# One more wait on GpSimd: the last add of tile 0's expert outputs comes after tile 1's route

## The chip, the cores and the metric

The kernel runs on one Trainium2 chip, on all 8 of its cores, each of which computes one image of the batch. The time is the device time of the slowest core in microseconds, as the median of several executions.

## What is computed

The input holds 8 images of 64 channels and 16x16 pixels. Two layers follow one another, each with a residual connection: a deformable convolution over the channel-normalized image, and a mixture of 16 experts over the normalized tokens, of which each token takes the best two. Only the second matters here:

```
logits = t @ gate_w + gate_b                   # per token: 16 numbers
probs = softmax(logits); top_probs, top_idx = top_k(probs, 2)
dispatch = sum(one_hot(top_idx) * top_probs / sum(top_probs))
h1 = t @ w1[e]; h2 = t @ w2[e]                 # every expert e, 64 -> 128
expert_out[e] = (silu(h1) * h2) @ w3[e]        # 128 -> 64
x = t_residual + sum over e of expert_out[e] * dispatch[e]
```

All 16 experts are computed for all tokens, and `dispatch` (zero but for two experts of a token) weighs them.

## The kernel before

A core's 256 tokens are two tiles of 128, with a token on each partition. The program is written engine by engine, each with its own list of instructions in a fixed order, and the engines meet only in semaphores: an instruction counts one up when it is done, and another engine waits for a value. The change is in the last stage, the experts.

`EXPERT_STEPS` cuts this stage into nine steps, numbered q from 0: steps 0 to 3 are the four quads of experts of tile 0, steps 4 to 6 three quads of tile 1, and steps 7 and 8 its last four experts in two pairs. A step goes through four engines. TensorE multiplies the tokens by both weights (`hidden`, line 1063), ScalarE takes `silu` of the first product (line 899), VectorE multiplies this by the second product, which it reads from PSUM (`hid`, line 688), TensorE multiplies that by the output weights (`expert_out`, line 1078), and VectorE scales the result by `disp` (line 701; for steps 6 to 8 it scales and sums expert by expert, lines 713 and 719). TensorE's order is `hidden(q)`, then `expert_out(q - 1)`, so it works one step ahead.

A quad's scaled outputs go to `total` for the first quad of a tile and to one of two `scaled` buffers for others. GpSimd adds the latter to `total` (`add_scaled`, line 407): step 1, 2 and 3 for tile 0 and step 5 for tile 1. It also adds the residual (line 416) and folds the four sums of `total` into one by two adds (`sum_total`, lines 421 and 423). For tile 0 this is the result, which SP stores (line 324). For tile 1 it is `base`, which VectorE adds to its own partial sums (`merge_base`, line 726) ahead of the last two steps' scaling; then come the last sum (line 731) and the second store.

The weights `disp` of a tile come from its route, eleven steps on VectorE (`route`, lines 607 to 636) that work on at most 16 numbers a partition: the logits, the best eight and their places, the difference `gdif` of the best two, then (after GpSimd's power, `gate_exp`, line 388) `gden`, its reciprocal, the second share `gp` as a product (line 628, two inputs in SBUF), two `hotp` (line 632) and their sum `disp` (line 636). Each counts `s_route[j]` up by one, so that `ROUTE["disp"]` is the count of a complete route. The second half of tile 1's route lies on VectorE between the scale of step 3 and the `hid` of step 5; GpSimd's add of step 3 is released by the same scale, and its order from there is `add_scaled(3)`, `sum_total(0)`, `add_residual(1)`, `add_scaled(5)`, `sum_total(1)`.

Of the kernel before, what the change touches and what calls it, by code (L numbers as in the profile page):

```python
# [93 lines left out]
ROUTE = Steps("logit", "max", "gdif", "index", "indexf", "den", "p0", "p1", "hotp0", "hotp1", "disp")  # L94


def block_kernel(nc, x_tokens, w_pos, w_xl, positions, small, w_out, gate, gate_bias, w1, w2, w3, out):
    with ExitStack() as ctx:
        def sb(name, shape, dt=F32):
            return ctx.enter_context(nc.sbuf_tensor(name, shape, dt))  # L100

        def sem(name):
            return ctx.enter_context(nc.semaphore(name))
# [71 lines left out]
        disp = sb("disp", [P, TILES, E])  # L175
# [82 lines left out]
        s_route = [sem(f"s_route{j}") for j in range(TILES)]  # L258
# [42 lines left out]
        def expert_reads(steps):  # L301

            return sum(1 if q in WHOLE[j] else n for q, (j, _, n) in enumerate(EXPERT_STEPS[:steps]))
# [24 lines left out]
        def _(pool):  # L328
# [73 lines left out]
            def add_scaled(q):  # L402

                j = EXPERT_STEPS[q][0]
                pool.wait_ge(s_acc, expert_reads(q + 1))
                pool.wait_ge(s_total, {1: 0, 2: 2, 3: 3, 5: 5}[q])
                nc.gpsimd.tensor_tensor(total[:, j], total[:, j], scaled[q % 2][:], ALU.add).then_inc(s_total, 1)  # L407

            def add_residual(j):
# [17 lines left out]
            gate_exp(0)  # L427
            token_deviation(1)
            add_scaled(1)
            add_residual(0)  # L430
            add_scaled(2)
            gate_exp(1)
            add_scaled(3)
            sum_total(0)
            add_residual(1)
# [737 lines left out]
```

## Time and profile before

| | |
|---|---|
| median of 3 runs | 58.01 us (58.0 to 58.13) |
| the profiled execution | 57.98 us |
| its span, slowest core | 56.2 us (cores 55.4 to 56.2) |
| TensorE busy | 49.7 us, 88% of the span |
| VectorE busy | 42.7 us, 76% |
| ScalarE busy | 29.8 us, 53% |
| GpSimd busy | 24.7 us, 44% |

Times in the trace are counted from the start of a core's span. A busy share is a mean over stages with different limits; the stage of the experts, from about 36 us on, is to be read by itself. The span runs from the first to the last instruction of a core, and the device time holds some time around it. A line of the instructions in order of time gives the start, the length, the engine, the line of the program and the tiles written and read; instructions of an engine overlap a little, as one starts while the one before it drains. Matrix products show up with more instructions than the program has, since one in float32 takes several.

### The profile page before, as it was taken

What the parts mean: (1) busy time and instruction counts of PE and PEld (TensorE: products, weight loads), DVE (VectorE), ACT (ScalarE), POOL (GpSimd) and SP (SyncE); (2) the same over time, 40 slices, a digit from 0 to 9 for tenths busy, and PEclk for the clock granted to TensorE, in tenths of its full rate; (3) what the DMA queues carried; (4) which work ended last, traced back from release to release, by engine and by line L of the source; (5) the groups of instructions that cost most, each with busy time, mean ns of one, the idle gap of its engine ahead of it and who ended that gap; (6) DMA issues with size and microseconds to landing.
All of it is one profiled execution on the core that took longest, in us unless ns stands there. A gap on an engine that the chain in (4) does not pass through costs nothing.

```text
span 56.2 us, 2069 instructions; the slowest of 8 cores (55.4 to 56.2 us)
## 1 busy us (share of the span) xinstructions
PE 49.7 (88%) x808; PEld 42.1 (75%) x808; DVE 42.7 (76%) x152; ACT 29.8 (53%) x68; POOL 24.7 (44%) x41
## 2 busy tenths in 40 slices
PE   2999999977979999999999998999999999799500
PEld 1678599845968888989898986997888988578300
DVE  3844769998999899995726287689978899996860
ACT  0440403899999999974998173148042244213200
POOL 4349002939999287699100030003030784628100
PEclk9999999999999999999999999999999999999985
DMA  0594308999930000000000000000000000010001
GB/s 0 107 121 103 127 0 192 251 210 187 315 96 12 12 0 0 0 0 0 17 0 0 0 12 0 0 0 0 12 0 0 0 12 6 0 23 0 0 6 23
DMA packets 1554, 2.59 MB, mean 46 GB/s; under 512 B 772, under 2 KB 1160, under 8 KB 1416
## 3 DMA queue, kind: packets, MB, share of 16 engines
q1 hardware_dynamic: 1248, 2.07, 15.6%
q10 hardware_dynamic: 296, 0.39, 4.6%
q8 instruction: 6, 0.10, 0.7%
q14 instruction: 4, 0.03, 0.2%
HBM read 2.39 MB, written 0.07 MB: 44 GB/s over the span
## 4 chain that ended last, share of the span: by engine, by line
PE 63%; DVE 18%; ACT 9%; issue 5%; DVEq 0%
PE banks L999 18%; PE banks L980 12%; PE banks L1063 12%; PE banks L915 8%; PE banks L1078 5%; ACT silu L899 3%; PE banks L1033 3%; DVE samp L573 2%; ACT wgt_t L805 2%; PE banks L942 2%; DVE partial L719 1%; DVE hid L688 1%; DVE hrow L494 1%; ACT hcol L840 1%; DVE wcount L486 1%
## 5 line engine op out<-in xcount | busy, mean ns | idle before, releaser
L573 DVE COPY_PREDICATED samp<-beyond,banks 128x128 f32<-128x128 uint32 x36 | 10.7, 301 | 3.5 <-ACT samp L797 2.6
L999 PE MATMUL banks<-win,wgt_t 128*64 128x80 f32 x288 | 11.9, 236 | 0.3 <-ACT wgt_t L805 0.3
L999 PEld LDWEIGHTS banks<-win,wgt_t 128*64 128x64 f32 x288 | 10.5, 137 | 1.9 <-issue 1.2
L980 PE MATMUL banks<-ident,wgt 128*128 128x128 f32 x72 | 10.0, 280 | 0.7 <-DVE wgt L286 0.3
L286 POOL TENSOR_TENSOR wgt<-wrow,hcol 128x1024 f32<-128x1024 f32 x5 | 9.6, 1931 | 2.2 <-DVE banks L518 1.3
L805 ACT ACTIVATE wgt_t<-banks 128x512 f32<-128x512 f32 x18 | 9.8, 588 | 1.2 <-PE banks L980 1.2
L899 ACT ACTIVATE silu<-banks 128x512 f32<-128x512 f32 (+1 forms) x9 | 5.0, 550 | 10.3 <-PE banks L1063 10.3
L1063 PE MATMUL banks<-y_ch,w12s 64*128 64x128 f32 x128 | 9.4, 284 | 0.0
L980 PEld LDWEIGHTS banks<-ident,wgt 128*128 128x128 f32 x72 | 7.7, 141 | 2.0 <-DVE wgt L286 0.8
L1063 PEld LDWEIGHTS banks<-y_ch,w12s 64*128 64x128 f32 x128 | 7.9, 187 | 0.4
L915 PE MATMUL banks<-warm 128*128 128x256 bf16 x30 | 6.3, 381 | 1.1 <-DVE warm L441 1.1
L1078 PE MATMUL banks<-w3s,hid 128*64 128x64 f32 x128 | 5.7, 229 | 1.1 <-DVE hid L688 1.1
L688 DVE TENSOR_TENSOR hid<-silu,banks 128x512 f32<-128x512 f32 (+1 forms) x9 | 5.6, 623 | 1.1 <-ACT silu L899 1.0
L361 POOL TENSOR_TENSOR hcol<-px,cst 128x384 f32<-128x384 f32 (+1 forms) x5 | 4.3, 884 | 4.9 <-DVE px L557 3.9
L1078 PEld LDWEIGHTS banks<-w3s,hid 128*64 128x64 f32 x128 | 4.5, 137 | 2.3 <-DVE hid L688 1.6
L915 PEld LDWEIGHTS banks<-warm 128*128 128x128 bf16 x30 | 3.8, 134 | 2.5 <-DVE warm L441 1.1
L286 DVE TENSOR_TENSOR wgt<-banks,hcol 128x512 f32<-128x512 f32 (+1 forms) x6 | 5.0, 863 | 0.1
L382 POOL TENSOR_TENSOR rstd<-var_eps,minus_half 128x1 f32<-128x1 f32 x2 | 1.1, 550 | 8.9 <-DVE var_eps L593 8.9
L832 ACT ACTIVATE hcol<-hcol 128x384 f32<-128x384 f32 (+2 forms) x6 | 3.1, 520 | 2.6 <-DVE hcol L555 2.6
L407 POOL TENSOR_TENSOR total<-total,scaled 128x256 f32<-128x256 f32 x4 | 2.9, 728 | 3.1 <-DVE scaled L701 3.1
L797 ACT ACTIVATE samp<-banks 128x128 f32<-128x128 f32 x9 | 2.5, 276 | 2.9 <-PE banks L999 2.8
L840 ACT ACTIVATE hcol<-hcol 128x384 f32<-128x384 f32 (+2 forms) x6 | 3.1, 522 | 0.1
(106 smaller groups left out, 62.4 us busy)
## 6 DMA issues: line engine op xcount, KB each, us to landing
w12s<-in_w SPq DMA_DIRECT2D x2, 512.0 KB, 6.6
w3s<-in_w SPq DMA_DIRECT2D x1, 512.0 KB, 9.2
wxl<-in_w_xl ACTq DMA_DIRECT2D x1, 360.0 KB, 5.2
wp<-in_w_pos SPq DMA_DIRECT2D x1, 180.0 KB, 4.0
wo<-in_w_out SPq DMA_DIRECT2D x1, 160.0 KB, 7.3
x_tok<-in_x SPq DMA_DIRECT2D x1, 64.0 KB, 2.0
out_tokens<-result SPq DMA_DIRECT2D x2, 32.0 KB, 1.5
cst<-in_small ACTq DMA_DIRECT2D x1, 20.0 KB, 2.2
```

Of the source, the lines that this page charges most:

```text
L286: return eng.tensor_tensor(wgt[n % WGT_BUFS][:, lo:hi], row_factors(units[0], units[-1] + 1).unsqueeze(3).broadcast_to(shape), hcol[:, s, ...
L361: nc.gpsimd.tensor_tensor(hcol[:, SAMPLES * j + lo:SAMPLES * j + hi, :], px[:, j, lo:hi].unsqueeze(2).broadcast_to(shape), col_no.unsqueez ...
L573: nc.vector.copy_predicated(samp[:, 2 * n:2 * n + 2].rearrange("p u g c -> p (u g) c"), past[:, 2 * G * n:2 * G * (n + 1), v - 1].unsqueez ...
L688: nc.vector.tensor_tensor(hid[q % 2][:, 0:width], silu[q % 2][:, 0:width], banks[:, H2_BANK + q % 2, 0:width], ALU.mult).then_inc(s_hid, 1)
L805: nc.scalar.activation(wgt_t[u % EVAC_BUFS][:], banks[:, TR_BANK + u % 2, :] .rearrange("p (a t) -> p a t", a=PAIRS), ACT.Copy).then_inc(s ...
L840: nc.scalar.activation(cols, cols, ACT.Relu, bias=1.0, scale=-1.0).then_inc(s_hcol, 1)
L899: nc.scalar.activation(silu[q % 2][:, 0:width], banks[:, H1_BANK + q % 2, 0:width], ACT.Silu).then_inc(s_silu, 1)
L915: nc.tensor.matmul(banks[:, MM_BANK, 0:2 * P], warm[:, 0:P], warm[:, 0:2 * P], start=True, stop=True)
L980: last = nc.tensor.transpose(banks[:, TR_BANK + u % 2, P * a:P * (a + 1)], wgt[n % WGT_BUFS][:, g:g + 2].rearrange("p g r w -> p (g r w)") ...
L999: last = nc.tensor.matmul(slots[half, :, 0:CW], wgt_t[u % EVAC_BUFS][:, a, half], win[:, a], start=True, stop=True)
L1063: last = nc.tensor.matmul(banks[:, bank + q % 2, P * i:P * (i + 1)], w12[rows, first + i, :], y_ch[rows, j], start=True, stop=True)
L1078: last = nc.tensor.matmul(banks[half, EO_BANK + q % 2, C * i:C * (i + 1)], hid[q % 2][:, tokens], w3s[:, first + i, :], start=True, stop=True)
```

## The change

Ahead of its add of step 3, GpSimd waits for one thing more: that the route of tile 1 is complete. Nothing else is changed.

```
                 j = EXPERT_STEPS[q][0]
                 pool.wait_ge(s_acc, expert_reads(q + 1))
                 pool.wait_ge(s_total, {1: 0, 2: 2, 3: 3, 5: 5}[q])
+                if q == 3:
+                    pool.wait_ge(s_route[1], ROUTE["disp"])
                 nc.gpsimd.tensor_tensor(total[:, j], total[:, j], scaled[q % 2][:], ALU.add).then_inc(s_total, 1)
```

## Rows read from the trace of the kernel before

**Rows 1.** Spans of the cores: the slowest, with its granted TensorE clock.

```profile
core 7: 56.2 us, clock 1.000
```

**Rows 2.** The chain that ended last: start, us on the chain, what.

```profile
47.35 0.53 DVE gp L628
...
52.81 0.23 DVE partial L726
```

**Rows 3.** VectorE in order of time, tile 0's route: start us, us, engine, line.

```profile
38.87 0.15 DVE L622 TENSOR_SCALAR gden<-gexp 128x1 f32<-128x1 f32 x1
...
39.95 0.68 DVE L688 TENSOR_TENSOR hid<-silu,banks 128x512 f32<-128x512 f32 x1
```

**Rows 4.** VectorE in order of time, tile 1's route and the steps after it.

```profile
46.97 0.14 DVE L622 TENSOR_SCALAR gden<-gexp 128x1 f32<-128x1 f32 x1
...
48.00 0.43 DVE L632 TENSOR_SCALAR hotp<-cst,top_nof,gp 128x16 f32<-128x16 f32 x1
48.47 0.17 DVE L636 TENSOR_TENSOR disp<-hotp 128x16 f32<-128x16 f32 x1
48.56 0.68 DVE L688 TENSOR_TENSOR hid<-silu,banks 128x512 f32<-128x512 f32 x1
49.16 0.42 DVE L701 TENSOR_TENSOR total<-banks,disp 128x256 f32<-128x256 f32 x1
49.49 0.68 DVE L688 TENSOR_TENSOR hid<-silu,banks 128x512 f32<-128x512 f32 x1
50.08 0.42 DVE L701 TENSOR_TENSOR scaled<-banks,disp 128x256 f32<-128x256 f32 x1
51.09 0.42 DVE L688 TENSOR_TENSOR hid<-silu,banks 128x256 f32<-128x256 f32 x1 [0.58 <-ACT silu L899]
...
52.34 0.42 DVE L688 TENSOR_TENSOR hid<-silu,banks 128x256 f32<-128x256 f32 x1
```

**Rows 5.** Lines 628, 632 and 616: shortest, median and longest ns, starts.

```profile
L628 DVE TENSOR_TENSOR gp<-gexp,gp x2: 159/346/533, 39.3 to 47.3; 128x1 f32<-128x1 f32 x2
L632 DVE TENSOR_SCALAR hotp<-cst,top_nof,gp x4: 282/292/431, 39.3 to 48.0; 128x16 f32<-128x16 f32 x4
L616 DVE TENSOR_TENSOR gdif<-top x2: 159/328/497, 37.8 to 45.1; 128x1 f32<-128x1 f32 x2
```

**Rows 6.** GpSimd in order of time from 44.88 us to its last instruction.

```profile
44.88 0.73 POOL L407 TENSOR_TENSOR total<-total,scaled 128x256 f32<-128x256 f32 x1 [0.24 <-DVE scaled L701]
...
47.13 0.73 POOL L407 TENSOR_TENSOR total<-total,scaled 128x256 f32<-128x256 f32 x1 [0.88 <-DVE scaled L701]
47.94 0.46 POOL L421 TENSOR_TENSOR pair_sum<-total 128x128 f32<-128x128 f32 x1
48.48 0.34 POOL L423 TENSOR_TENSOR result<-pair_sum 128x64 f32<-128x64 f32 x1
49.72 0.32 POOL L416 TENSOR_TENSOR total<-total,x 128x64 f32<-128x64 f32 x1 [0.89 <-DVE total L701]
50.58 0.73 POOL L407 TENSOR_TENSOR total<-total,scaled 128x256 f32<-128x256 f32 x1 [0.55 <-DVE scaled L701]
...
51.92 0.32 POOL L423 TENSOR_TENSOR base<-pair_sum 128x64 f32<-128x64 f32 x1
```

**Rows 7.** TensorE in order of time: products of steps 5 to 7.

```profile
47.60 1.16 PE L1063 MATMUL banks<-y_ch,w12s 64*128 64x128 f32 x16
49.29 0.69 PE L1078 MATMUL banks<-w3s,hid 128*64 128x64 f32 x16 [0.53 <-DVE hid L688]
49.91 0.72 PE L1063 MATMUL banks<-y_ch,w12s 64*128 64x128 f32 x8
50.55 0.69 PE L1078 MATMUL banks<-w3s,hid 128*64 128x64 f32 x16
```

**Rows 8.** ScalarE in order of time: the `silu` of step 6.

```profile
48.81 0.60 ACT L899 ACTIVATE silu<-banks 128x512 f32<-128x512 f32 x1 [1.11 <-PE banks L1063]
```

**Rows 9.** DMA issues: queue, transfers, KB each, us to landing.

```profile
out_tokens<-result SPq DMA_DIRECT2D x2, 32.0 KB, 1.5
```

More of the change, by code:

```diff
@@ L406, in add_scaled @@
                 pool.wait_ge(s_total, {1: 0, 2: 2, 3: 3, 5: 5}[q])
+                if q == 3:
+                    pool.wait_ge(s_route[1], ROUTE["disp"])
                 nc.gpsimd.tensor_tensor(total[:, j], total[:, j], scaled[q % 2][:], ALU.add).then_inc(s_total, 1)
```

## The prediction

> **What bounds the kernel now.** I read the profile in this order: spans of the cores, the chain that ended last, then VectorE, GpSimd, TensorE and ScalarE in order of time over the last ten microseconds. All eight cores run the same program and the time is that of the slowest; core 7 has the longest at 56.2 us [rows 1], so every clock time below is core 7's, counted from its span's start. The profiled execution took 57.98 us, 1.78 us more than that span, and the median of the three runs is 58.01 us. I keep the 1.78 us fixed.
>
> The chain of waits is to be read for what stands on it in the last stage, where tile 1's experts run: `gp` at 47.35 us, a product of 128x1 numbers, is a link of 0.53 us, and `partial` at 52.81 us (line 726, the merge with `base`) is near the end [rows 2]. From the merge to the end of the span nothing but VectorE and the store of tile 1 follows, which the change leaves alone. So the question is by how much the merge at 52.81 us moves, and the whole gain has to come through the link at 47.35 us.
>
> **Why that link is long.** Tile 0 runs the same steps with GpSimd idle: from the start of `gden` at 38.87 us to the start of the next `hid` at 39.95 us it is 1.08 us [rows 3]. Tile 1 takes from 46.97 to 48.56 us, 1.59 us [rows 4]. The difference, 0.51 us, is the pool on which the change can draw. Two instructions carry it. The two `gp` products of line 628 took 159 and 533 ns, which is 0.37 us more in tile 1; of the four `hotp` the longest took 431 against a median of 292 ns, 0.14 us more [rows 5]. GpSimd's add of tile 0's last quad runs from 47.13 to 47.86 us and its `pair_sum` from 47.94 to 48.40 us [rows 6]. The long `gp` ends at 47.35 + 0.53 = 47.88 us, and the long `hotp` at 48.00 + 0.43 = 48.43 us [rows 2, 4]: each ends some 0.02 to 0.03 us after the GpSimd instruction beside it. A third case fits: `gdif`, two SBUF inputs too, took 159 ns in tile 0 and 497 ns in tile 1, where it stood beside the add that began at 44.88 us [rows 5, 6]. So I read it as VectorE being held until GpSimd's instruction ends, not as VectorE being slow.
>
> **The added wait.** It does nothing to the data and costs GpSimd no instruction that counts as busy. The trace of before shows no such wait. The nearest is the wait of the last such add for line 701: that scale ends at 50.08 + 0.42 = 50.50 us and the add starts at 50.58 us [rows 4, 6], 0.08 us later, and I price the new wake-up at that. Its other end is zero, if the add starts as `disp` ends; GpSimd has nothing else to do in that time, so neither end reaches the sum. With the add out of the way the route takes tile 0's time: `hid` for step 5 (tile 1's second quad) starts at 46.97 + 1.08 = 48.05 us, 0.51 us earlier. `disp` starts 0.09 us ahead of that `hid`, as at 48.47 against 48.56 us, and lasts 0.17 us [rows 4]: 47.96 to 48.13 us. GpSimd's add then starts at 48.21 us instead of 47.13 us.
>
> **What the earlier `hid` is worth.** VectorE's `hid` of step 5 lasts 0.68 us and now ends at 48.73 us. TensorE takes up its output product 0.05 us after (48.56 + 0.68 = 49.24 to 49.29 us) [rows 4, 7], so at 48.78 us. TensorE is free by then: the first products of step 6 run from 47.60 us for 1.16 us [rows 7], to 48.76 us. The hidden products of step 7 follow 0.62 us later (49.29 to 49.91), at 49.40 us, and TensorE is free for the next output product 0.64 us after that (49.91 to 50.55) [rows 7], at 50.04 us.
>
> Here a second limit takes over. That output product (step 6) needs `hid` of step 6, and this needs `silu` of step 6, which runs from 48.81 to 49.41 us on ScalarE [rows 8] and comes from products that start at 47.60 us and don't move. So this `hid` starts at 49.44 us rather than 49.49 us, only 0.05 us earlier, ends at 50.12 us, and the output product starts at 50.17 us with the same 0.05 us. Before it started at 50.55 us [rows 7]. **The gain left is 50.55 - 50.17 = 0.38 us** of the 0.51.
>
> From there the steps keep their distances. `hid` of step 8 started 1.79 us after that product (50.55 to 52.34 us) [rows 4, 7]: 51.96 us. VectorE must be free for that: `hid` of step 7 started 1.18 us after its first products (49.91 to 51.09), so 50.58 us, and between it and the `hid` of step 8 there were 1.25 us at most of VectorE's own work, which ends by 51.83 us. The merge follows `hid` of step 8 by 0.47 us (52.34 to 52.81): 52.43 us, if GpSimd's `base` is there.
>
> **What is queued behind the wait.** Everything GpSimd has left: `sum_total(0)` with its two adds, the residual add of tile 1, the last add of scaled outputs, and the two adds that make `base`. On them hang three others. First, SP's store of tile 0, after `sum_total(0)`: 48.21 + 0.81 (47.13 to 47.94) + 0.54 (47.94 to 48.48) + 0.34 = 49.90 us instead of 48.82 [rows 6]. It is 32 KB with 1.5 us to landing [rows 9], over by about 51.5 us; the store of tile 1 comes more than 2 us later, so this delay of 1.08 us costs nothing. Second, VectorE's scale of step 5 writes a buffer that the moved add reads: the add ends at 48.94 us, the scale comes 0.59 us after `hid` of step 6 (49.49 to 50.08) [rows 4], at 50.03 us. It is covered by 1.09 us. Third, the merge. The residual add starts at 49.90 + 0.08 = 49.98 us (before 49.72) and ends at 50.30 us; the scale of tile 1's first quad that it also needs (0.60 us after `hid` of step 5) ends at 48.65 + 0.42 = 49.07 us. The last add could then start at 50.38 us, but the scale of step 5 ends only at 50.45 us, so it starts at 50.53 us, and `base` ends 1.66 us later (50.58 to 51.92 + 0.32 = 52.24) [rows 6], at 52.19 us. The merge is ready at 52.43 us: 0.24 us of cover, less the wake-up (0.08 us by the same price) leaves 0.16 us.
>
> **Does the moved add hold other work?** The add and the sums now lie beside `hid` and the scales of steps 4 to 6. Each of those reads one operand from PSUM. `hid` of step 7 (128x256) took 0.42 us at 51.09 us beside the add that ran from 50.58 to 51.31 us, and 0.42 us at 52.34 us with GpSimd done [rows 4, 6]. I take zero; the bound above is the 0.37 us that `gp` lost, for each instruction so held.
> The Trainium skill, "SBUF — State Buffer", section "Who interferes with whom", speaks against moving GpSimd work blindly: VectorE and GpSimd share a port pair as an exclusive lock, and the second to start is blocked in full, though a VectorE instruction with at most one SBUF input, outside the two-port modes, does not take part. By its first half the moved add could hold the next `hid`; by its second it can't, and the sum stays; the pair of 0.42 us agrees with the second half.
>
> **The sum.** 57.98 - 0.38 = 57.60 us for the profiled execution; the median lay 0.03 us above it, so 57.63 us.
>
> **Rivals.**
> 1. *No change.* `gp` and `hotp` are long for a reason of their own and stay so. Then `disp` ends at 48.64 us, the add starts at 48.72 us, and GpSimd's line behind it (0.81 + 0.54 + 0.42 + 0.40 + 1.66 = 3.83 us to the end of `base`) ends at 52.55 us, still ahead of 52.81 us. 58.01 us. Against it: three instructions end with, or are long beside, a GpSimd instruction, and their twins in tile 0 are short. For it: one trace, and starts and ends on GpSimd are rough.
> 2. *Part of the gain.* `base` becomes the last to arrive, since its cover is only 0.16 us: a slip of 0.25 to 0.37 us somewhere in GpSimd's 3.83 us gives back 0.09 to 0.21 us. 57.72 to 57.84 us.
> 3. *Slower.* The moved add and `hid` exclude each other after all. `hid` of step 5 starts first (48.05 us), the scale behind it ends at 49.07 us, and the add starts only then: `base` at 49.07 + 3.83 = 52.90 us, the merge at 52.98 us, 0.17 us late; if the sums in turn wait for `hid` and scale of step 6 (`hid` held to the add's end at 49.80 us and over at 50.48 us, the scale at 50.81 us), `base` comes at 50.81 + 0.54 + 0.42 + 0.40 + 1.66 = 53.83 us and the merge 1.10 us late. 58.18 to 59.1 us. It decides from an add that starts after 52.73 - 3.83 = 48.90 us, 0.69 us behind the forecast. Against it stand the two equal `hid`.
> 4. *All of it.* If step 6's `silu` didn't bind, the 0.51 us would pass through: 57.50 us.
>
> **How the numbers follow.** Forecast 0.72, with 57.50 (case 4, 0.02 of this) to 57.72 us; part of the gain 0.12; no change 0.11; slower 0.05. A measurement of this kernel tells a change from none at about 0.3%, 0.17 us, so at 57.84 us: forecast and case 2 are faster, 0.84; same 0.11; slower 0.05. The range takes in the first two, 57.50 to 57.84 us, and leaves 0.16 out.
>
> **What would show it.** Right: `gp` of tile 1 near 0.16 us and both `hotp` near 0.29; the add starting some 0.08 us behind `disp`; TensorE's idle time before step 5's output product down from 0.53 to under 0.15 us; `hid` of step 6 released by `silu`; the merge near 52.43 us with `base` done before it. Wrong: `gp` still long (case 1), the merge released by GpSimd (case 2), or `hid` longer than 0.69 us or the add longer than 0.73 us where they overlap (case 3).

## The result, and the profile after

The changed kernel takes 57.79 us as the median of 8 runs, the kernel before 58.11 us of 8: 0.32 us less, a ratio of 0.9949 with a 95% interval of 0.9931 to 0.9967. In a second comparison (`e7_change_again`, below) it was 57.75 against 58.07 us, 0.9940 [0.9924, 0.9955]. The forecast was 0.38 us less, which is a ratio of 0.9935. As a time it was 57.63 us, counted from the earlier median of 58.01 us; of the 0.16 us that the measured 57.79 us lies above it, 0.10 us is the median of the kernel before, which came out higher in this comparison, and 0.06 us the smaller gain. One execution each of e3 and e9 below took 62.8 us, with some cores at a granted clock of about 0.84, and the ratios leave these two out.

The profiled execution of the changed kernel is the longest of the eight, 58.06 us, with a span of 56.3 us on core 2. That is no contradiction: the cores of one execution reach tile 1's `gden` at different times (46.25 to 46.97 us in the kernel before, 46.27 to 47.45 us in the changed one), and the longest core of this execution was late there already. What the change does is therefore read from `gden` on. VectorE in order of time, changed kernel, core 2 (lines are two higher than in [rows 4]):

```profile
47.45 0.14 DVE L624 TENSOR_SCALAR gden<-gexp 128x1 f32<-128x1 f32 x1
...
47.83 0.16 DVE L630 TENSOR_TENSOR gp<-gexp,gp 128x1 f32<-128x1 f32 x1
47.91 0.49 DVE L634 TENSOR_SCALAR hotp<-cst,top_nof,gp 128x16 f32<-128x16 f32 x2
48.43 0.17 DVE L638 TENSOR_TENSOR disp<-hotp 128x16 f32<-128x16 f32 x1
48.52 0.68 DVE L690 TENSOR_TENSOR hid<-silu,banks 128x512 f32<-128x512 f32 x1
49.12 0.42 DVE L703 TENSOR_TENSOR total<-banks,disp 128x256 f32<-128x256 f32 x1
49.92 0.69 DVE L690 TENSOR_TENSOR hid<-silu,banks 128x512 f32<-128x512 f32 x1 [0.39 <-ACT silu L901]
50.53 0.42 DVE L703 TENSOR_TENSOR scaled<-banks,disp 128x256 f32<-128x256 f32 x1
...
52.46 0.42 DVE L690 TENSOR_TENSOR hid<-silu,banks 128x256 f32<-128x256 f32 x1 [0.20 <-ACT silu L901]
52.92 0.23 DVE L728 TENSOR_TENSOR partial<-partial,base 128x64 f32<-128x64 f32 x1
```

`gp` is down from 0.53 to 0.16 us and the two `hotp` to 0.49 us together; from `gden` to the `hid` of step 5 it is 1.07 us (1.59 in [rows 4]). The `hid` of step 6 now waits 0.39 us for `silu`. From `gden` to the merge it is 5.47 us, where [rows 2, 4] give 52.81 - 46.97 = 5.84 us. On the eight cores that distance was 5.83 or 5.84 us before and is 5.46 or 5.47 us after: each core gains 0.37 us, which lies inside the interval of the measured times (0.19 to 0.40 us). TensorE and ScalarE of the same core in order of time:

```profile
48.09 1.16 PE L1065 MATMUL banks<-y_ch,w12s 64*128 64x128 f32 x16
...
49.26 0.69 PE L1080 MATMUL banks<-w3s,hid 128*64 128x64 f32 x16
49.29 0.60 ACT L901 ACTIVATE silu<-banks 128x512 f32<-128x512 f32 x1 [1.11 <-PE banks L1065]
...
49.87 0.71 PE L1065 MATMUL banks<-y_ch,w12s 64*128 64x128 f32 x8
...
50.67 0.69 PE L1080 MATMUL banks<-w3s,hid 128*64 128x64 f32 x16
```

TensorE's idle time of 0.53 us ahead of step 5's output product [rows 7] is gone: the products of step 6 end at 48.09 + 1.16 = 49.25 us and it goes on at 49.26 us. In its place there is a gap of 0.09 us before step 6's output product (49.87 + 0.71 = 50.58 to 50.67 us). GpSimd of the same core:

```profile
49.12 0.73 POOL L409 TENSOR_TENSOR total<-total,scaled 128x256 f32<-128x256 f32 x1 [2.38 <-DVE disp L638]
49.94 0.47 POOL L423 TENSOR_TENSOR pair_sum<-total 128x128 f32<-128x128 f32 x1
50.48 0.32 POOL L425 TENSOR_TENSOR result<-pair_sum 128x64 f32<-128x64 f32 x1
50.76 0.32 POOL L418 TENSOR_TENSOR total<-total,x 128x64 f32<-128x64 f32 x1
51.23 0.73 POOL L409 TENSOR_TENSOR total<-total,scaled 128x256 f32<-128x256 f32 x1
52.03 0.46 POOL L423 TENSOR_TENSOR pair_sum<-total 128x128 f32<-128x128 f32 x1
52.57 0.32 POOL L425 TENSOR_TENSOR base<-pair_sum 128x64 f32<-128x64 f32 x1
```

Here one thing is not as forecast. `disp` ends at 48.43 + 0.17 = 48.60 us, and the add starts at 49.12 us, 0.52 us later instead of 0.08 us; on all eight cores it starts 0.69 to 0.70 us after the start of `disp`. From there GpSimd works without a pause of more than 0.15 us, `base` ends at 52.89 us, and the merge starts at 52.92 us. The chain that ended last shows it too (start, us, what):

```profile
48.43 0.19 DVE disp L638
48.62 0.02 issue
48.64 0.04 POOLq L408
48.68 0.44 issue
49.12 0.74 POOL total L409
...
51.12 0.02 POOLq L406
51.13 0.09 issue
51.23 0.74 POOL total L409
...
52.92 0.24 DVE partial L728
```

`POOLq L408` is the wait for the route. It is an instruction of its own on GpSimd's sequencer, and 0.44 us pass between its end and the add. From `disp` on the chain now runs through GpSimd and no more through ScalarE and TensorE. A merge released by GpSimd is the prediction's own sign for its case 2, part of the gain; but `hid` of step 8 ends at 52.46 + 0.42 = 52.88 us, at the same time as `base`, so it cost 0.01 us at most (5.47 us against the 5.46 us of the forecast).

### The profile page after: what moved, and what is told of

Its sections match the earlier page's. It is cut to its first block, busy times and chain, and to the rows that moved or that the text cites. A ratio compares the mean times of both kernels' runs of the same rounds, so it can differ in the third digit from the quotient of the medians.

```text
span 56.3 us, 2069 instructions; the slowest of 8 cores (55.1 to 56.3 us)
## 1 busy us (share of the span) xinstructions
PE 49.9 (89%) x808; PEld 42.0 (75%) x808; DVE 42.4 (75%) x152; ACT 29.8 (53%) x68; POOL 24.7 (44%) x41
## 3 DMA queue, kind: packets, MB, share of 16 engines
HBM read 2.39 MB, written 0.07 MB: 44 GB/s over the span
## 4 chain that ended last, share of the span: by engine, by line
PE 50%; DVE 16%; issue 11%; ACT 9%; POOL 8%; POOLq 1%; DVEq 0%
PE banks L1001 18%; PE banks L982 12%; PE banks L1065 9%; POOL total L409 3%; PE banks L1035 3%; PE banks L1080 2%; ACT silu L901 2%; DVE samp L575 2%; ACT wgt_t L807 2%; POOL pair_sum L423 2%; PE banks L944 2%; DVE partial L721 1%; POOL rstd L349 1%; PE banks L924 1%; DVE hrow L496 1%
## 5 line engine op out<-in xcount | busy, mean ns | idle before, releaser
L834 ACT ACTIVATE hcol<-hcol 128x384 f32<-128x384 f32 (+2 forms) x6 | 3.1, 520 | 2.6 <-DVE hcol L557 2.6
L388 POOL TENSOR_TENSOR gexp<-euler,gdif 128x1 f32<-128x1 f32 x2 | 1.1, 550 | 4.8 <-DVE gdif L618 4.7
```

## The experiments

Three things were to be settled: that GpSimd's instruction holds VectorE's, which limit keeps 0.13 of the route's 0.51 us, and where the late start comes from and what it costs. The table gives, for core 2 of each kernel, the length of `gp`, then starts in us after the start of tile 1's `gden` (the end for `base`), then the median against that of the kernel before in the same comparison, and the ratio with its interval.

| kernel | `gp` | `hid` 5 | add | output product 6 | `hid` 8 | `base` ends | merge | us, before | ratio |
|---|---|---|---|---|---|---|---|---|---|
| before | 0.53 | 1.58 | 0.16 | 3.57 | 5.37 | 5.26 | 5.83 | | |
| changed | 0.16 | 1.07 | 1.67 | 3.22 | 5.01 | 5.44 | 5.47 | 57.79, 58.11 | 0.9949 [0.9931, 0.9967] |
| e1 | 0.16 | 1.07 | 1.23 | 3.22 | 5.01 | 5.23 | 5.47 | 57.67, 58.12 | 0.9925 [0.9910, 0.9940] |
| e2 | 0.16 | 1.06 | 2.16 | 3.21 | 5.00 | 5.91 | 5.94 | 58.13, 58.12 | 1.0009 [0.9996, 1.0022] |
| e3 | 0.16 | 1.50 | 0.62 | 3.49 | 5.29 | 5.23 | 5.75 | 57.98, 58.12 | 0.9976 [0.9965, 0.9988] |
| e4 | 0.53 | 0.83 | 0.16 | 3.44 | 5.24 | 5.46 | 5.70 | 57.99, 58.12 | 0.9975 [0.9960, 0.9991] |
| e5 | 0.53 | 1.59 | 0.17 | 3.59 | 5.38 | 5.27 | 5.84 | 58.08, 58.07 | 0.9998 [0.9986, 1.0010] |
| e6 | 0.16 | 1.07 | 1.23 | 3.07 | 4.86 | 4.98 | 5.32 | 57.47, 58.07 | 0.9902 [0.9884, 0.9920] |
| e7 (changed) | 0.16 | 1.06 | 1.67 | 3.21 | 5.00 | 5.43 | 5.47 | 57.75, 58.07 | 0.9940 [0.9924, 0.9955] |
| e8 (as e1) | 0.16 | 1.07 | 1.23 | 3.21 | 5.01 | 5.24 | 5.47 | 57.72, 58.07 | 0.9931 [0.9914, 0.9949] |
| e9 | 0.16 | 1.06 | 1.64 | 3.21 | 5.00 | 5.39 | 5.46 | 57.64, 58.12 | 0.9917 [0.9884, 0.9949] |
| e10 | 0.16 | 1.07 | 1.67 | 3.21 | 5.00 | 5.42 | 5.46 | 57.59, 58.12 | one run |

**e1: the same waits in another order.** Against the changed kernel:

```
+                if q == 3:
+                    pool.wait_ge(s_route[1], ROUTE["disp"])
                 pool.wait_ge(s_acc, expert_reads(q + 1))
                 pool.wait_ge(s_total, {1: 0, 2: 2, 3: 3, 5: 5}[q])
-                if q == 3:
-                    pool.wait_ge(s_route[1], ROUTE["disp"])
```

> The changed kernel with the wait for the route written ahead of the two others, so that it is the one that the add itself carries and the two others go into a separate wait ahead of it. In the changed kernel the add began 0.52 us after disp ended, on every core. Theory A (the late start is the price of a wait that comes last in a separate instruction): the add begins about 0.08 us after disp, 1.23 us after the start of tile 1's gden instead of 1.67 us. Theory B (the add can't begin while the hid of step 5 streams on VectorE, which takes 0.60 us): the add still begins 0.5 us after disp, together with the scale of step 4. In both the merge stays 5.46 us after gden, since hid of step 8 releases it, and the time is that of the change, about 0.35 us below the kernel before; by A base then ends about 0.2 us ahead of the merge instead of 0.03 us.

VectorE and GpSimd in order of time, core 2:

```profile
47.24 0.17 DVE L638 TENSOR_TENSOR disp<-hotp 128x16 f32<-128x16 f32 x1
47.33 0.68 DVE L690 TENSOR_TENSOR hid<-silu,banks 128x512 f32<-128x512 f32 x1
...
47.49 0.73 POOL L409 TENSOR_TENSOR total<-total,scaled 128x256 f32<-128x256 f32 x1 [1.94 <-DVE disp L638]
...
49.83 0.73 POOL L409 TENSOR_TENSOR total<-total,scaled 128x256 f32<-128x256 f32 x1 [0.40 <-DVE scaled L703]
...
51.17 0.32 POOL L425 TENSOR_TENSOR base<-pair_sum 128x64 f32<-128x64 f32 x1
...
51.73 0.23 DVE L728 TENSOR_TENSOR partial<-partial,base 128x64 f32<-128x64 f32 x1
```

The add starts 0.08 us after `disp` ends (47.41 to 47.49 us). Theory A holds and B falls: the `hid` is in flight from 47.33 to 48.01 us while the add starts, and both have their usual lengths, 0.68 and 0.73 us. `base` ends 0.24 us ahead of the merge instead of 0.03, and the merge stays at 5.47 us: the late start had used up the cover and cost nothing beyond it.

**e7 and e8: the change and e1 side by side.** No edit beyond those above.

> The changed kernel once more, beside the one with its wait written first. Theory: the late start of the add (0.52 us after disp) only uses up the cover of base, and the merge comes 5.46 us after gden in both: 0.37 us below before, no difference between the two that a measurement can tell. Rival: the late start costs time, some 0.1 us, and this one lies that much above the other.

> The changed kernel with the wait for the route written first, beside the changed kernel on the same chip. Theory: merge 5.46 us after gden, time equal to the changed kernel's within 0.05 us, 0.37 us below before. Rival: about 0.1 us below the changed kernel.

57.75 and 57.72 us against 58.07: 0.03 us apart, with intervals that overlap for the most part. The 0.12 us between the first measurements of the two (57.79 and 57.67 us) didn't come back. These times alone would leave the rival's 0.1 us open; the merge, at 5.46 or 5.47 us on every core of both, decides for the theory.

**e5: the added wait, already met.** Against the changed kernel:

```
-                    pool.wait_ge(s_route[1], ROUTE["disp"])
+                    pool.wait_ge(s_route[1], ROUTE["gdif"])
```

> The changed kernel, but the added wait is for gdif, a step of tile 1's route that is long done when the add comes up (GpSimd itself has waited for it one instruction earlier). It stands in the separate instruction, as in the changed kernel. Theory A (a late start comes from a separate wait that is the last to be met, not from there being one wait more): the add begins 0.08 us after the scale of step 3 as in the kernel before, 0.16 us after gden, gp takes 0.53 us, the merge comes 5.83 us after gden: no change, 58.1 us. Rival (any third wait costs 0.4 us on GpSimd): the add begins 0.6 us after gden, gp is short again, and the time lies 0.1 us or more below before.

The add starts 0.17 us after `gden`, `gp` is 0.53 us again, and the ratio is 0.9998 [0.9986, 1.0010]. One more wait, already met, costs nothing here; the gain is that of the later add.

**e9 and e10: which wait stands apart.** e9 leaves out the wait for the scale, which comes ahead of `disp` on VectorE anyway, so that the separate instruction holds the route's alone; e10 gives the add the wait for `total` and the separate instruction the two others. The waits of step 3 alone, those of the other steps left out:

```
e9:       pool.wait_ge(s_total, 3)
          pool.wait_ge(s_route[1], ROUTE["disp"])
e10:      pool.wait_ge(s_total, 3)
          pool.wait_ge(s_acc, expert_reads(q + 1))
          pool.wait_ge(s_route[1], ROUTE["disp"])
```

> The changed kernel with two waits at the add of step 3 instead of three: the one for scaled outputs is left out, since disp comes after that scale on VectorE anyway. The add itself carries the wait for total, and the wait for the route stands alone in the separate instruction ahead of it. In the kernel before, the residual add of tile 1 has its last wait in such an instruction with one condition and began 0.14 us after it was met. Theory A1 (it is a separate instruction with two conditions that lets go late): the add begins about 0.14 us after disp, 1.29 us after gden. Theory A2 (any separate wait that is met last costs this add 0.5 us): it begins 1.67 us after gden as in the changed kernel. The merge comes at 5.46 us in both and the time is that of the change, 57.75 us.

> The changed kernel with the three waits in another order: the add carries the one for total, and the separate instruction holds the waits for scaled outputs and for the route, the latter as the last to be met. Theories A1 and A2 both say that the add begins 1.67 us after gden as in the changed kernel; a start at 1.23 to 1.3 us would say that the wait for total in the separate instruction, not the place of the route's, was at fault.

The chain of e9, core 2, and its add:

```profile
47.72 0.02 POOLq L407
...
48.18 0.74 POOL total L411
```

The wait ends at 47.74 us and the add starts at 48.18 us: 0.44 us again, as in the changed kernel, and 1.64 us after `gden`. e10's add starts at 1.67 us. A2 holds for this add: it is late when the separate wait is met last, whatever else that instruction holds.

That it isn't so for every instruction shows in [rows 6]: the residual add at 49.72 us came 0.14 us after its scale ended (49.16 + 0.42 = 49.58 us [rows 4]), though that wait stands apart too. The size of the add isn't what sets the two apart. In the changed kernel the last add of scaled outputs, of 128x256 as well, has as its last wait the separate one for `total` (`POOLq L406` in the chain above), which the residual add before it counts up, and it starts 0.15 us after that ended (50.76 + 0.32 = 51.08 to 51.23 us). Nor does idle time alone: in e2 GpSimd had been idle for 2.88 us, and the add, which carries its last wait itself, started 0.08 us after its scale. What was not tried is a long idle time before a separate wait other than the route's: it was 2.36 to 2.39 us for the late adds, and from 0.35 to 1.11 us for the residual adds that began 0.14 or 0.15 us behind their scale (the kernel before, e3, e4, e5). The cause of the 0.44 us stays open.

**e3: the add beside the two `hotp`.** The edit of e1, but with the route's `gp` as the step to wait for; against the kernel before, with the two lines ahead of the other waits (the first, `if q == 3:`, left out here):

```
+                    pool.wait_ge(s_route[1], ROUTE["p1"])
```

> The changed kernel with the wait for the route's gp instead of its last step, written first: the add now begins beside the two hotp. gp starts 0.38 us after gden, ends at 0.54 us, and the add begins at about 0.62 us and lasts to 1.35 us. Theory (hotp too is held by GpSimd, as the hotp of 0.43 us beside pair_sum showed): gp takes 0.16 us, a hotp takes about 0.7 us instead of 0.29, hid of step 5 begins about 1.6 us after gden as in the kernel before, and the time is that of the kernel before, 58.1 us within 0.1. Rival 1 (only instructions with two inputs in SBUF are held): both hotp take 0.29 us and disp is the long one, to 1.35 us or so; hid at 1.45 us, time 0.1 to 0.15 us below before. Rival 2 (no holding; something else made gp long): everything short, hid of step 5 at 1.07 us, time as changed, 57.75 us.

VectorE, GpSimd and TensorE in order of time, core 2:

```profile
47.35 0.16 DVE L630 TENSOR_TENSOR gp<-gexp,gp 128x1 f32<-128x1 f32 x1
...
47.59 0.72 POOL L409 TENSOR_TENSOR total<-total,scaled 128x256 f32<-128x256 f32 x1 [1.33 <-DVE gp L630]
47.62 0.72 DVE L634 TENSOR_SCALAR hotp<-cst,top_nof,gp 128x16 f32<-128x16 f32 x1
...
48.38 0.17 DVE L638 TENSOR_TENSOR disp<-hotp 128x16 f32<-128x16 f32 x1
48.39 0.48 POOL L423 TENSOR_TENSOR pair_sum<-total 128x128 f32<-128x128 f32 x1
...
49.20 0.69 PE L1080 MATMUL banks<-w3s,hid 128*64 128x64 f32 x16 [0.44 <-DVE hid L690]
...
50.46 0.69 PE L1080 MATMUL banks<-w3s,hid 128*64 128x64 f32 x16
```

The add moved by 0.46 us against the kernel before, and the long instruction moved with it: `gp` is short, and the second `hotp` takes 0.72 us and ends at 48.34 us, 0.03 us after the add (47.59 + 0.72 = 48.31 us). This settles the first question: VectorE's instruction is held until GpSimd's ends, and a `tensor_scalar` from SBUF is held as well as a product of two SBUF inputs. It is the theory by the length of the `hotp` alone. The `hid` of step 5 came at 1.50 us, between the theory's 1.6 and rival 1's 1.45 us, and the time is 0.14 us below before, more than the theory's 0.1 us and inside rival 1's 0.1 to 0.15 us; but rival 1 had both `hotp` at 0.29 us and `disp` long, and `disp` took its usual 0.17 us. So not every instruction beside GpSimd's is held: `disp`, a sum of two SBUF inputs, started 0.01 us ahead of `pair_sum`. In the kernel before (core 7) the reciprocal, with one input, started at 47.15 us, 0.02 us behind the add, and took 0.16 us, as in tile 0.

**e4: `hid` of step 5 ahead of the two `hotp`, without the added wait.** Against the kernel before:

```
-            for step in route_steps[ROUTE["indexf"]:]:
+            for step in route_steps[ROUTE["indexf"]:ROUTE["p1"]]:
                 route(1, step)
             hidden(5)
+            for step in route_steps[ROUTE["p1"]:]:
+                route(1, step)
             scale_experts(4)
```

> The kernel before, without the added wait, but with VectorE's hid of step 5 taken between gp and the two hotp. gp stays long (0.53 us), hid of step 5 begins about 0.85 us after gden, earlier than in the changed kernel (1.07 us) and in the kernel before (1.59 us). Theory (silu of step 6 and TensorE's own work set the second limit): step 5's output product begins no earlier than in the changed kernel, 1.81 us after gden, hid of step 6 at 2.47 us, step 6's output product at 3.22 us, and the merge at 5.46 to 5.50 us: the time is that of the change, 0.33 to 0.38 us below before. Rival (every gain of that hid passes on): the merge at 5.84 - 0.74 = 5.1 us and 57.4 us.

VectorE, core 2:

```profile
46.46 0.14 DVE L622 TENSOR_SCALAR gden<-gexp 128x1 f32<-128x1 f32 x1
...
47.29 0.68 DVE L688 TENSOR_TENSOR hid<-silu,banks 128x512 f32<-128x512 f32 x1
47.89 0.63 DVE L632 TENSOR_SCALAR hotp<-cst,top_nof,gp 128x16 f32<-128x16 f32 x2
48.55 0.18 DVE L636 TENSOR_TENSOR disp<-hotp 128x16 f32<-128x16 f32 x1
48.83 0.42 DVE L701 TENSOR_TENSOR total<-banks,disp 128x256 f32<-128x256 f32 x1
49.17 0.68 DVE L688 TENSOR_TENSOR hid<-silu,banks 128x512 f32<-128x512 f32 x1
```

The rival falls: the `hid` of step 5 is 0.75 us earlier than before, and the merge gains only 0.13 us. The size that I had expected is wrong, however. The `hid` of step 6 came at 2.71 us and not at 2.47, because on VectorE the route's rest and the scale of step 4 now stand between the two. The merge followed it: 2.99 us later (2.71 to 5.70), as in the changed kernel (2.47 to 5.47, 3.00 us). Here the `hid` of step 6 is the gate, not that of step 5. In e3 it is the other way round: the `hid` of step 6 comes at 2.47 us, as in the changed kernel, but step 6's output product only at 3.49 us, when TensorE is free of step 5's output product (from 2.23 us) and of the block behind it. The later of the two decides when step 6's output product starts, and the merge follows that by 2.25 or 2.26 us in every kernel but e2. The change has both early; the order of e4 gives the second away.

**e6: first products of step 6 ahead of step 4's output product**, on top of e1 (its two lines left out here):

```
                 if q == 3:
                     y_transpose(1)
-                if q >= 1:
+                if q >= 1 and q != 5:
+                    if q == 6:
+                        expert_out(4)
                     expert_out(q - 1)
```

> The changed kernel with its wait written first, and TensorE takes the first products of step 6 ahead of the output product of step 4 instead of behind it. Theory (what is left of the route's gain is lost to the silu of step 6, which waits for those products): silu of step 6 begins about 1.22 us after gden instead of 1.84, hid of step 6 then follows the scale of step 4 at about 2.17 us instead of 2.47, step 6's output product begins at 3.06 us, now behind step 7's first products on TensorE, instead of 3.22, and the merge comes at 5.31 us instead of 5.46: about 0.15 us below the changed kernel, 57.55 us. Rival (TensorE is the bound all along): the output products pushed back delay the scale of step 4 and with it hid of step 6 to 2.47 us or later, and nothing is gained.

ScalarE, VectorE and TensorE in order of time, core 2:

```profile
47.85 0.60 ACT L901 ACTIVATE silu<-banks 128x512 f32<-128x512 f32 x1 [0.36 <-PE banks L1065]
...
48.48 0.42 DVE L703 TENSOR_TENSOR total<-banks,disp 128x256 f32<-128x256 f32 x1
...
48.82 0.68 DVE L690 TENSOR_TENSOR hid<-silu,banks 128x512 f32<-128x512 f32 x1
49.18 0.72 PE L1065 MATMUL banks<-y_ch,w12s 64*128 64x128 f32 x8
...
49.83 0.69 PE L1080 MATMUL banks<-w3s,hid 128*64 128x64 f32 x16
```

`silu` of step 6 starts 1.09 us after `gden` (46.76 us) instead of 1.84, and the `hid` of step 6 follows the scale at once, at 2.06 us instead of 2.47. The merge comes at 5.32 us, 0.15 us earlier, as expected; the time is 57.47 against 58.07 us, 0.9902 [0.9884, 0.9920]. That shows the second limit by taking it away, and it is the best of the kernels here: 0.60 us below before where the change had 0.32 in the same comparison. Of the 0.41 us by which that `hid` is earlier, step 6's output product gets 0.15: it now waits for TensorE itself, whose products of step 7 run ahead of it.

**e2: the add one `hid` and one scale later still.** Against the kernel before:

```
-                pool.wait_ge(s_acc, expert_reads(q + 1))
+                pool.wait_ge(s_acc, expert_reads(5 if q == 3 else q + 1))
```

> The kernel before, with GpSimd's add of step 3 released by the scale of step 4 instead of that of step 3: later than the route by one hid and one scale. Theory (the cover of GpSimd's line is used up in the changed kernel, so any further delay shows in full): the route is as short as in the changed kernel, the add begins 2.17 us after gden instead of 1.67 us, base ends at 5.94 us and the merge at 5.97 us after gden, against 5.84 in the kernel before and 5.46 in the changed one: slower than the kernel before by about 0.13 us, 58.2 us. Rival (base isn't near the bound): merge at 5.46 us, time as in the changed kernel, 57.75 us.

GpSimd and VectorE, core 2:

```profile
52.34 0.32 POOL L423 TENSOR_TENSOR base<-pair_sum 128x64 f32<-128x64 f32 x1
...
52.69 0.23 DVE L726 TENSOR_TENSOR partial<-partial,base 128x64 f32<-128x64 f32 x1 [0.52 <-POOL base L423]
```

The route is as short as in the changed kernel and the `hid` of step 8 as early (5.00 us), but VectorE idles 0.52 us until `base` is done. The add is 0.49 us later than in the changed kernel, and the merge 0.47 us: no cover is left. The whole gain is given back, 1.0009 [0.9996, 1.0022]; the 0.13 us of slowdown that the theory had was not seen in the time (58.13 against 58.12 us), though the interval reaches as far, and the merge is 0.11 us later than before.

## Why the prediction was right, and the step that missed

Against the start of `gden` the forecast stands as follows.

| step | forecast | changed kernel |
|---|---|---|
| `gp`, two `hotp` at tile 0's lengths | 0.16, 0.49 us | 0.16, 0.49 us |
| `hid` of step 5 | 1.08 us | 1.07 us |
| add of step 3 | 1.24 us | 1.67 us |
| `hid` of step 6, released by `silu` | 2.47 us | 2.47 us |
| output product of step 6 | 3.20 us | 3.22 us |
| `hid` of step 8 | 4.99 us | 5.01 us |
| `base` ends | 5.22 us | 5.44 us |
| merge | 5.46 us | 5.47 us |

*Why the link was long.* Right, and shown by e3: moving the add moves the long instruction.

*What the earlier `hid` is worth.* Right in size, 0.38 us forecast and 0.37 us on every core, and in cause: `silu` of step 6 keeps the rest. e6 shows it by moving that `silu`.

*The added wait.* This step missed. The nearest row, the last add behind its scale, priced the wake-up at 0.08 us with zero as the other end; it was 0.52 us, outside both ends. In that row the wait that came last was the one that the add carries; the added wait, written third, became part of a separate instruction (e1, e9). A row of the same engine and operation was not near enough: which of an instruction's waits is met last is part of the match. Nor would a row of that kind have been enough: the residual add [rows 6], behind a separate wait, gives 0.14 us. Why this add took 0.52 us stays open.

*What is queued behind the wait.* The order was right and the cover of `base` saved the sum. Between e1, where the add is on time, and the changed kernel the add differs by 0.44 us and the end of `base` by 0.21 us: the pause before the last add, where GpSimd waits 0.40 us for VectorE's scale in e1 and 0.15 us, only for its own residual add, in the changed kernel, took up the rest, and the 0.24 us between `base` and the merge shrank to 0.03 us. The forecast's "neither end reaches the sum" held by that 0.03 us, with a wake-up that lay outside both ends: in this step the number came out right by luck. Rival 2 named this very place, and its sign, the merge released by GpSimd, is what the chain shows; only its loss of 0.09 to 0.21 us stayed away. The times alone don't tell the two apart, as 57.79 us lies in the 57.72 to 57.84 us of rival 2; the merge does, 0.37 us earlier on each core, and so does e1, where the add is on time and the merge comes no earlier.

*Does the moved add hold other work?* Right: the add beside the `hid` of step 5 leaves it at 0.68 us (e1). By the Trainium skill, "SBUF — State Buffer", section "Who interferes with whom", a VectorE instruction with at most one SBUF input, outside the two-port modes, stays out of the lock, and a `tensor_scalar` in a two-port mode takes part. The 0.68 us of `hid` in e1 agrees with the first half, and the `hotp` of 0.72 us in e3 is in line with the second, though no run here shows in which mode it ran.

*Rivals.* No change, slower and all of the gain didn't occur. Rival 3 put the turn to slower at an add that starts 1.93 us after `gden` (48.90 us there). By e2, where the merge follows the add by 5.94 - 2.16 = 3.78 us, it lies at 5.83 - 3.78 = 2.05 us.

## What to carry to other kernels

An instruction of 128x1 elements that takes 0.5 us on VectorE is worth a look at what GpSimd runs beside it: its end, a few hundredths behind GpSimd's, gives the hold away, and a wait that keeps GpSimd's long work, if it can wait, out of a short serial chain pays as far as the next gate behind that chain, here 0.37 of 0.51 us. Follow the pushed-back engine to its last product and count the cover before moving it, with room for a late wake-up: 0.08 us was priced, and it was 0.52 us. Where the cover is short, write the wait that will be met last first, so that the instruction itself carries it; here that brought the add forward by 0.44 us and no time. And look which engine feeds the next gate: reordering TensorE by one block gave 0.15 us more.

## What the runs showed of the hardware that was not expected

- For GpSimd's add of step 3 the place of the wait that is met last decides the start: 0.08 us from the event to the add where the add carries the wait (e1, e2), 0.49 to 0.52 us where it stands in the instruction ahead (changed kernel, e9, e10). Other instructions behind a separate wait started after 0.14 or 0.15 us: the residual add of the kernel before, and the last add of scaled outputs, of the same size, in the changed kernel. What sets them apart stays open.
- A `hotp` of 16 elements a partition, a `tensor_scalar` with one tensor input, was held for 0.43 us beyond its usual length by a GpSimd add (0.72 against 0.29 us in e3), as fully as a product with two; `disp`, started 0.01 us ahead of GpSimd's `pair_sum` in e3, was not held (0.17 us).
